# Own x tiles, a third c buffer and a decay clip on ScalarE in a two-layer recurrent kernel

**Trace summary.** How to read it: one execution, slowest core, us unless ns; L and a number is a source line. 1 busy time by engine, 2 the same in 40 slices (tenths; PEclk the granted TensorE clock), 3 DMA queues, 4 the chain that set the end, 5 groups by cost and what they waited for, 6 DMA issues and landing times.

```text
span 1008.2 us, 11771 instructions; the slowest of 8 cores (997.3 to 1008.2 us)
## 1 busy us (share of the span) xinstructions
PE 804.1 (80%) x3865; PEld 377.6 (37%) x3936; DVE 685.3 (68%) x1141; ACT 642.3 (64%) x821; POOL 96.3 (10%) x118
## 2 busy tenths in 40 slices
PE   1475569899798899877999999989999998176760
PEld 1352224444344444332454444435544443142320
DVE  5748669833695388969431688873238888859994
ACT  5679779956688676866496445647754565165651
POOL 0025300010200000101100001110000111000000
PEclk9999889999999999999899999989999999589885
DMA  8994169689987148673400013340003465203222
GB/s 246 346 340 150 63 173 323 202 250 307 303 248 208 43 85 175 110 152 74 115 1 1 11 21 64 62 75 21 1 1 15 49 64 55 40 1 20 22 21 21
DMA packets 41739, 112.93 MB, mean 112 GB/s; under 512 B 4240, under 2 KB 19344, under 8 KB 40400
## 3 DMA queue, kind: packets, MB, share of 16 engines
q1 hardware_dynamic: 31664, 84.91, 27.7%
q0 software_dynamic: 10016, 27.27, 18.1%
HBM read 94.34 MB, written 17.83 MB: 111 GB/s over the span
## 4 chain that ended last, share of the span: by engine, by line
PE 43%; issue 21%; ACT 17%; DMA 7%; DVE 7%; SPq 2%; POOL 1%; DVEq 0%; ACTq 0%; POOLq 0%
PE ps L394 15%; PE ps L430 12%; PE ps L404 10%; PE ps L492 3%; DMA w1f<-w1p 2%; DMA stage<-w2p 2%; ACT stage L1016 2%; DMA stage<-l1p 2%; ACT hq L1022 2%; ACT absdump L951 1%; SPq L282 1%; ACT x1n L1082 1%; ACT xslot L1090 1%; ACT w1f L1016 1%; ACT x1n L1074 1%
## 5 line engine op out<-in xcount | busy, mean ns | idle before, releaser
L430 PE MATMUL ps<-xslot,l1q 128*128 128x512 bf16 x1005 | 237.7, 393 | 44.1 <-ACT l_gt L1181 20.6
L394 PE MATMUL ps<-xslot,w1q 128*128 128x512 bf16 x994 | 241.4, 396 | 16.5 <-ACT hq L1022 8.0
L404 PE MATMUL ps<-hq,w2q 128*128 128x512 bf16 x751 | 168.5, 379 | 0.8
L430 PEld LDWEIGHTS ps<-xslot,l1q 128*128 128x128 fp8e4 x1024 | 100.5, 101 | 175.7 <-issue 69.4
L394 PEld LDWEIGHTS ps<-xslot,w1q 128*128 128x128 fp8e4 x1024 | 101.1, 101 | 135.6 <-issue 36.1
L1022 ACT ACTIVATE hq<-ps,vp 128x512 bf16<-128x512 f32 x128 | 87.7, 693 | 65.0 <-PE ps L394 64.8
L404 PEld LDWEIGHTS ps<-hq,w2q 128*128 128x128 fp8e4 x768 | 75.1, 98 | 90.8 <-issue 0.3
L1174 ACT ACTIVATE l_al<-l_al 128x512 f32<-128x512 f32 x32 | 20.2, 630 | 123.1 <-DVE l_al L745 123.1
L1215 POOL DMA_DIRECT2D outT<-l_c x32 | 28.2, 881 | 575.1 <-DVE l_c L779 575.1
L1016 ACT ACTIVATE stage<-stage,scl 128x1024 int32<-128x1024 f32 x51 | 57.3, 1142 | 26.0 <-DMA stage<-w2p 20.3
L492 PE MATMUL ps<-hq,w2q 128*128 128x512 bf16 x251 | 57.0, 387 | 4.1 <-DVE w2q L704 3.8
(11 more groups left out here) (208 smaller groups left out, 1236.6 us busy)
## 6 DMA issues: line engine op xcount, KB each, us to landing
stage<-w2p SPq DMA_DIRECT2D x58, 512.0 KB, 6.8
w1f<-w1p SPq DMA_DIRECT2D x8, 2048.0 KB, 40.3
w1f<-l1p SPq DMA_DIRECT2D x29, 512.0 KB, 10.4
stage<-l1p SPq DMA_DIRECT2D x25, 512.0 KB, 6.5
outT<-l_c POOLq DMA_DIRECT2D x33, 256.0 KB, 5.7
xtile<-x SPq DMA_DIRECT2D x16, 512.0 KB, 14.8
xring<-xT POOLq DMA_DIRECT2D x27, 256.0 KB, 4.5
outT<-xring POOLq DMA_DIRECT2D x27, 256.0 KB, 6.0
```

Source lines behind the costliest of these rows:

```text
L394: m = e.matmul(bank(b), w1q[p][:, c * 128:(c + 1) * 128], X[g][:, c, :], start=(c == 0), stop=(c == DC - 1))
L404: m = e.matmul(bank(b), w2q[j][:, c * 128:(c + 1) * 128], hq[j][:], start=(j == 0), stop=(j == J - 1))
L430: m = e.matmul(bank(w), l1q[4 * c + w][:, d * 128:(d + 1) * 128], src[:, d, :], start=(d == 0), stop=(d == DC - 1))
```

**Timings so far.**

| What | Value |
|---|---|
| time, median of 3 runs | 1014.67 us (1011.4 to 1033.9) |
| profiled execution, time and span | 1009.71 us and 1008.2 us |
| TensorE matmul, VectorE, ScalarE, GpSimd busy | 80%, 68%, 64%, 10% |
| VectorE in the last five of 40 slices, tenths | 5, 9, 9, 9, 4 |
| TensorE in the last five slices, tenths | 7, 6, 7, 6, 0 |
| chain of waits: TensorE, issue, ScalarE, DMA, VectorE | 43%, 21%, 17%, 7%, 7% |
| ScalarE scaling of one weight block (L1016, 128x1024) | 1142 ns, 51 times |
| result of a block to the output (L1215) | 256 KB, 5.7 us from issue to landing |

**Reference program.**

```python
# x: (8, 2048, 1024); a ternary weight is clip(round(w / mean|w|), -1, 1) * scale
xn = layernorm(x)
# layer 0: a shifted mix and a 64-wide linear recurrence, gated by a feed-forward
s = recurrence(k, v of the mixed xn) @ output_w.T
g = silu(gelu(xn @ tern(W1).T + b1) @ tern(W2).T + b2)        # 1024 -> 4096 -> 1024
x = x + s * g
# layer 1: inputs rounded to 8 bits, ternary projections dt, b, c and f
xn = layernorm(x)
dt = clip(softplus(bitlinear(xn, W_dt)), 0.001, 1.0)
b_t, c_t = clip(bitlinear(xn, W_x), -5, 5)
alpha = exp(clip(dt * A, -10, 0))
prefix = cumprod(alpha)
h = prefix * cumsum(dt * b_t / prefix_shift)
x = x + h * tanh(c_t) * silu(xn @ tern(weight).T)
```

**Modification.** The last two x tiles of the epilogue (30, 31) get buffers of their own, loaded before the loop of group 3, and the scaled tiles of the last norm move to another place. The blocks of the last group rotate over three c buffers in place of two, and their alpha over two buffers; in that group the clip of dt * A at -10 is done on ScalarE, as Relu(z * a + 10) followed by Exp(x - 10). The very last block is added to x in SBUF, in two halves, each stored by the sync queue. In the first loop eight ternary blocks in place of five are made ahead of it, and the weight scale is taken at piece 25 in place of 26. The eighth silu of the epilogue gate of a group stands ahead of the last tanh, its output product after the next group's first projection piece, and that piece waits for the c evacuation in place of the gate. TensorE's wait for the row of scales moves from the loop's start to the first block's fourth projection. Ahead of the last norm, the tail of the block before is split: its mask goes between the roundings, the rest after them.

```diff
+        xe = [at("xend%d" % k, Y + 2048 * k, [128, GW], F32) for k in range(2)]
...
-        SCALE_P, EARLY = 26, 5
+        SCALE_P, EARLY = 25, 8
+        def early_at(p):
+            n = p - SCALE_P - 1
+            return range(n, n + 1) if n < 4 else range(2 * n - 4, 2 * n - 2)
...
         def xk(i):
-            return i if i < 8 else (i - 8) % 3
+            return i if i < 8 else (i - 8) % 3 if i < 30 else i - 22
+        def ck(k):
+            return k % 2 if k < LG * DC else (k - LG * DC) % 3
+        def cb_(k):
+            return sg[1] if ck(k) == 2 else cbuf[ck(k)]
+        def al_(k):
+            return sg[0] if k > LG * DC and k % 2 else L["al"]
...
+            for j in range(2):
+                h = slice(256 * j, 256 * (j + 1))
+                e.dma_start(out=outT[D - 128:D, S - GW + 256 * j:S - GW + 256 * (j + 1)], in_=xrb(G * DC - 1)[:, h])._wait_ge(
+                    s_end, j + 1).then_inc(s_fin, 16)
...
+                    if c == 0 and w == 3:
+                        e.wait_ge(s_rrow, g + 1)
...
                     if g > 1 and p == 0:
-                        e.wait_ge(s_gate, (g - 1) * DC)
+                        e.wait_ge(s_ct, (g - 1) * DC)
                     ffn1(g, p)
+                    if g > 1 and p == 0:
+                        omm(g - 1, 7, 7)
...
-                e.wait_ge(s_rrow, g)
...
                 omm(g, 6, 6)
-                omm(g, 7, 7)
+                if g == LG:
+                    omm(g, 7, 7)
...
-                if k >= 2:
-                    e.wait_ge(s_acc[k % 2], 16 * (k // 2))
+                if c_cnt(k) > 16:
+                    e.wait_ge(s_acc[ck(k)], c_cnt(k) - 16)
...
-                e.tensor_scalar(L["al"][:], L["z"][:], aneg[:, c:c + 1], -10.0, Alu.mult, Alu.max)._wait_ge(s_ln, k + 1).then_inc(s_dA, 1)
+                if g < LG:
+                    e.tensor_scalar(L["al"][:], L["z"][:], aneg[:, c:c + 1], -10.0, Alu.mult, Alu.max)._wait_ge(s_ln, k + 1).then_inc(s_dA, 1)
...
+                if k < G * DC - 1:
+                    e.tensor_mul(cb[:], cb[:], L["gt"][:])._wait_ge(s_gate, k + 1).then_inc(s_y, 1)
+                    return
+                e.wait_ge(s_xst[xk(k)], xr_cnt(k))
+                for j in range(2):
+                    h = slice(256 * j, 256 * (j + 1))
+                    m2 = dv(e.tensor_mul(cb[:, h], cb[:, h], L["gt"][:, h])._wait_ge(s_gate, k + 1))
+                    e.tensor_add(xrb(k)[:, h], cb[:, h], xrb(k)[:, h])._wait_ge(s_c, m2).then_inc(s_end, 1)
...
                     ep(LG, 7, 7)
-                    l1_tail(LG - 1, DC - 1, rec_n)
                     last_norm()
                     last_quant(0)
                     for tt in range(1, TT):
                         last_quant(tt)
+                        if tt == 1:
+                            l1_mask(LG - 1, DC - 1)
                         last_q_back(tt - 1)
                     last_q_back(TT - 1)
+                    l1_y(LG - 1, DC - 1)
...
                     if g == 1 and p > SCALE_P:
-                        clip(32 + p - SCALE_P - 1)
+                        for b in early_at(p):
+                            clip(32 + b)
...
                         e.wait_ge(s_scd, 3)
-                        tern(32 + p - SCALE_P - 1)
+                        for b in early_at(p):
+                            tern(32 + b)
...
-                    e.activation(L["al"][:], L["al"][:], Act.Exp)._wait_ge(s_dA, k + 1).then_inc(s_alp, 1)
+                    if g < G:
+                        e.activation(al[:], al[:], Act.Exp)._wait_ge(s_dA, k + 1).then_inc(s_alp, 1)
+                    else:
+                        e.wait_ge(s_y, max(k - 1, LG * DC))
+                        e.activation(al[:], L["z"][:], Act.Relu, scale=aneg[:, s:s + 1], bias=c_p10)._wait_ge(s_ln, k + 1).then_inc(s_dA, 1)
+                        e.activation(al[:], al[:], Act.Exp, bias=c_m10)._wait_ge(s_dA, k + 1).then_inc(s_alp, 1)
...
+                    if g < G and s == DC - 1:
+                        silu(g, 7, 5)
+                    e.activation(cb_(k)[:], cb_(k)[:], Act.Tanh, bias=bx[:, 8 + s:9 + s])._wait_ge(s_ct, k + 1).then_inc(s_tanh, 1)
...
-                if g < G:
-                    silu(g, 7, 5)
...
+                if i >= 30:
+                    e.wait_ge(s_td, J + 32)
...
+                if g == LG - 1:
+                    xload(30)
+                    xload(31)
```

More of the change, by code:

```diff
@@ L100, in build_core @@
         LG = G - 1
-        xsl = [at("xsl%d" % k, Y + 4096 * k, [128, D], F32) for k in range(2)]
+        xsl = [w1all[:].rearrange("p (u c) -> p u c", c=1024)[:, 6 + 2 * k:8 + 2 * k, 0:512] for k in range(2)]
         xnl = [at("xnl%d" % k, ZU + 4096 * k, [128, D], BF16) for k in range(2)]
@@ L148, in build_core @@
         c_eps, c_m23, zero = sm[:, 40:41], sm[:, 41:42], sm[:, 42:43]
+        c_p10, c_m10 = sm[:, 43:44], sm[:, 44:45]
         WN = ("w1", "w2", "dt", "x", "f")
@@ L170, in build_core @@
         s_spill, s_xback = sem("xn_spilled"), sem("xn_back")
-        s_xr, s_xst = [sem("xr_in%d" % k) for k in range(8)], [sem("x1_out%d" % k) for k in range(8)]
-        s_acc = [sem("y_added%d" % k) for k in range(2)]
+        s_xr, s_xst = [sem("xr_in%d" % k) for k in range(10)], [sem("x1_out%d" % k) for k in range(10)]
+        s_acc = [sem("y_added%d" % k) for k in range(3)]
+        s_end, s_fin = sem("last_sum"), sem("last_out")
         s_a0, s_d0, s_su, s_ow = sem("act_setup"), sem("dve_setup"), sem("setup_mm"), sem("ow_cast")
@@ L193, in build_core @@
         s_v, s_h, s_abv, s_abh, s_y = sem("v_made"), sem("h_scan"), sem("abs_v"), sem("abs_h"), sem("y_made")
+        s_mk = sem("mask")
         s_c = sem("dve_chain")
@@ L261, in xk, with c_cnt @@
         def xk(i):
-            return i if i < 8 else (i - 8) % 3
+            return i if i < 8 else (i - 8) % 3 if i < 30 else i - 22
         def xrb(i):
-            return xr[xk(i)] if xk(i) < 3 else L[("z", "bu", "v", "c0", "h")[i - 3]]
+            return xr[xk(i)] if xk(i) < 3 else L[("z", "bu", "v", "c0", "h")[i - 3]] if i < 8 else xe[i - 30]
         def xr_cnt(i):
             return 16 * len([q for q in range(i + 1) if xk(q) == xk(i)])
+        def ck(k):
+            return k % 2 if k < LG * DC else (k - LG * DC) % 3
+        def c_cnt(k):
+            return 16 * len([q for q in range(k + 1) if ck(q) == ck(k)])
+        def cb_(k):
+            return sg[1] if ck(k) == 2 else cbuf[ck(k)]
+        def al_(k):
+            return sg[0] if k > LG * DC and k % 2 else L["al"]
         def sgb(i):
@@ L329, in _ @@
                 e.dma_start(out=stage(k), in_=like(src, k)).then_inc(s_S[k], 16)
+            for j in range(2):
+                h = slice(256 * j, 256 * (j + 1))
+                e.dma_start(out=outT[D - 128:D, S - GW + 256 * j:S - GW + 256 * (j + 1)], in_=xrb(G * DC - 1)[:, h])._wait_ge(
+                    s_end, j + 1).then_inc(s_fin, 16)
+            e.wait_ge(s_fin, 32)
         @blk.tensor
@@ L566, in _ @@
             e.memset(c_m23, M23)
+            e.memset(c_p10, 10.0)
+            e.memset(c_m10, -10.0)
             e.memset(zero, 0.0)
@@ L729, in l1_evac @@
                 k = g * DC + c
-                cb = cbuf[k % 2]
+                cb = cb_(k)
                 if k:
@@ L736, in l1_evac @@
                 n = dv(e.tensor_scalar(L["bu"][:], L["bu"][:], bx[:, c:c + 1], 5.0, Alu.add, Alu.min)._wait_ge(s_bt, k + 1))
-                if k >= 2:
-                    e.wait_ge(s_acc[k % 2], 16 * (k // 2))
+                if c_cnt(k) > 16:
+                    e.wait_ge(s_acc[ck(k)], c_cnt(k) - 16)
+                elif k >= LG * DC:
+                    e.wait_ge(s_x1, G * DC)
                 e.scalar_tensor_tensor(cb[:], bank(2), wscl["x"], rrow[:], Alu.mult, Alu.mult)._wait_ge(s_l1, 4 * k + 3).then_inc(s_ct, 1)
@@ L744, in l1_rec_a @@
                 k = g * DC + c
-                e.tensor_scalar(L["al"][:], L["z"][:], aneg[:, c:c + 1], -10.0, Alu.mult, Alu.max)._wait_ge(s_ln, k + 1).then_inc(s_dA, 1)
+                if g < LG:
+                    e.tensor_scalar(L["al"][:], L["z"][:], aneg[:, c:c + 1], -10.0, Alu.mult, Alu.max)._wait_ge(s_ln, k + 1).then_inc(s_dA, 1)
+                else:
+                    e.wait_ge(s_ln, k + 1)
                 e.wait_ge(s_c, n)
@@ L751, in l1_rec_b, with l1_mask @@
                 e.wait_ge(s_c, n)
-                e.tensor_mul(L["v"][:], L["al"][:], L["bu"][:])._wait_ge(s_alp, k + 1).then_inc(s_v, 1)
+                e.tensor_mul(L["v"][:], al_(k)[:], L["bu"][:])._wait_ge(s_alp, k + 1).then_inc(s_v, 1)
                 if k:
                     e.wait_ge(s_y, k)
-                e.tensor_tensor_scan(L["h"][:], L["al"][:], L["v"][:], hcar[:, c:c + 1] if g else 0.0, Alu.mult, Alu.add)._wait_ge(
+                e.tensor_tensor_scan(L["h"][:], al_(k)[:], L["v"][:], hcar[:, c:c + 1] if g else 0.0, Alu.mult, Alu.add)._wait_ge(
                     s_v, k + 1).then_inc(s_h, 1)
```

(58 more changed lines are left out.)

**Effect.** The kernel now needs 2.4% less time.

The changed kernel takes 988.41 us (median of 4 runs, 987.38 to 989.76). Its ratio to the kernel before is 0.9758, with a 95% interval of 0.972 to 0.9795, or 24.5 us of the 1012.9 us that this comparison gives the kernel before. The profiled execution took 987.38 us. Executions that fell into a slower state of the chip, such as the one of 1033.9 us before, are left out of every ratio.

The account below looks back on a forecast made before the run. VectorE was taken to set the pace in the last group, with the largest gain ahead of it. Gains of 3 + 1.5 + 2.5 + 6 + 5 + 2 + 2 = 22 us gave 992 us, between 982 and 1003.

Parts of the forecast that it names:

- the ending: End of kernel: last block added in SBUF, two direct stores replace GpSimd issue and accumulating transfer; 2.5 us net.
- The way into the last norm: Ahead of the last group: preloaded x tiles and earlier silu end the add near 856, tail fills normalization gaps; 6 us.
- The last group: Last group, VectorE setting the pace: clip moved to ScalarE, 3 us over seven periods; third c buffer, about 1.5 us.
- The wait for an accumulating transfer: Last group: a third c buffer removes the one visible wait for an accumulating transfer, about 1.5 us.
- The two passages: Before groups 2 and 3: earlier silu removes TensorE's 3.26 us idle, but transposes need casts; 2.5 us each, 5 in all.
- The later wait for the row of scales: TensorE's scale wait, placed later, gives some 0.7 us three times, 2 us.
- the three blocks fewer in the first loop: First loop: three fewer ternary blocks, 1.14 us of ScalarE each, 3 us less 1 us for fuller projections before it.

**Why the prediction was right, and where its terms were not.**

The prediction was 992 us, from a sum of 22 us, and the kernel took 988.41, which is 24.5 us less than before by the ratio of 0.9758. The total is right, but two of its terms missed in opposite directions, one by 5.6 us and one by over 4, so that it came out this close is in part luck.

The largest part of the measured gain, and the main cause, is the ending: 8.1 us. Before, GpSimd issued the accumulating transfer of the last block, waited until it had landed, and only then began a closing drain of 7.53 us, after which the program ended. In the changed kernel the last block is added in SBUF and stored by the sync queue, GpSimd is through one block earlier, and its drain of 7.45 us runs beside the last block: from the end of the last block's product with h to the end of the program it takes 6.09 us in place of 14.17. With only the ending put back the kernel took 995.59 us, and this stage 14.18 us. That it is the drain and not the shorter way of the data is shown by the kernel before with nothing but GpSimd's last waits moved to the sync queue: the same transfers, and the last stage shrank from 14.17 to 10.18 us (ratio 0.995, 0.993 to 0.9971). The other 4 us come with the last transfer's issue leaving GpSimd: on the slowest cores the drain begins 6.8 us behind the end of that product before and 1.7 us ahead of it after. The Trainium skill, "VectorE: DVE Perf Modes", section "The DRAIN you can't avoid", tells two kinds of DRAIN apart, the flush behind each VectorE instruction and those around a kernel, constant at about 12 ns on all engines. The one in which GpSimd leaves this program's block is neither, at 7,452 to 9,168 ns; the measurement decides.

1. The ending was put at 2.5 us, from the issue and the landing of the last transfer. This is the step that failed most. The drain was not in the sum: the profile's page doesn't count it as busy time, and the chain of waits ends with the issue of the last transfer at 995.6 us and names nothing in the 12.6 us behind it. The span ran 8.3 us past the landing of that transfer, and this could have been seen.

2. The way into the last norm was put at 6 us, and it gave 4.9 (23.67 to 18.76 us from the last evacuation of the third loop to the first statistics). On the slowest core of each kernel it gave 5.9 (24.66 to 18.76). The mechanism is the one foreseen, preloaded tiles and a tail that no longer stands ahead of the statistics: with the late loads and the tail put back the kernel took 995.01 us and this stretch 25.28 us.

3. The last group was put at 4.5 us, in two terms. A block takes 11.02 us in place of 11.52, less by what the clip took on VectorE (0.48 us), as forecast; no run put the clip back alone. The first block got 0.4 us longer (9.53 to 9.94), since in it VectorE waits for the two ScalarE steps, one after another, with nothing else to do. The wait for an accumulating transfer cost 1.5 us on the slowest core, but stood on three of the eight cores only, and is gone. The median gained 2.5 us between the blocks and 0.9 in the last one, the slowest core 4.2.

4. The two passages, from the last block of one loop to the first of the next, into groups 2 and 3 were put at 2.5 us each, for an idle time of TensorE that an earlier silu removes. They gave 0.3 and 0.4. TensorE does begin earlier: the second projection piece of group 3 is ready 3.4 us sooner. But then it waits 3.5 us, on every core, for the casts that the first transposes need, and at the fifth piece the median gain is 0.4 us and soon zero. The prediction named the casts, behind VectorE's tail and two epilogue adds, and allowed half of the idle time for them. It left out two things. One is that the early silu, which waits 1.34 us for an epilogue add and takes 0.69 us, stands ahead of ScalarE's steps for that tail: counted from the first evacuation of the loop's last block, these start 1.2 us later than before on a core at full clock (14.3 against 13.1 us), and the transposes 0.7 us later (23.5 us, against 22.8 on two cores before). The other is the clock, which decides how long a passage is in either kernel. In the passage into group 3 the granted clock was 1.00 throughout on some cores, and on the others it fell to 0.50 (1.2 GHz, where the loop had run at 2.4) while TensorE stood idle or shortly behind it: before, at the idle time ahead of the output product, and after, at the one ahead of the transposes. These rows show the whole passage on two cores before (the number behind the busy times is the granted clock):

```profile
651.50:740.00 88.50, 81.17 (x451) 40.00 (x459) 36.43 (x78) 58.59 (x76) 6.18 (x10) 0.96 0.15 31
653.40:739.10 85.70, 78.81 (x460) 39.36 (x459) 36.48 (x78) 58.82 (x76) 6.18 (x10) 1.00 0.18 34
```

and on two cores after:

```profile
648.00:736.50 88.50, 81.33 (x451) 40.37 (x458) 36.48 (x77) 58.41 (x76) 7.25 (x12) 0.96 0.17 36
649.10:734.70 85.60, 79.05 (x459) 39.11 (x458) 36.39 (x76) 58.32 (x75) 7.25 (x12) 1.00 0.17 38
```

At the same clock the passage into group 3 is as long after as before. With a mean of 1.00 it took 85.60, 85.65 and 86.39 us on three cores before and 85.68 on one after; with 0.98, 87.29 on one before and 87.34 to 87.37 on five after; with 0.96, 88.29 to 88.49 on four before and 88.45 and 88.50 on two after. So the 0.4 us of the median is the clock's mix over the cores, and the idle time that was removed gave nothing there. For the passage into group 2 no core before kept a clock of 1.00, so this can't be told apart in the same way.

With VectorE's two epilogue adds placed ahead of its tail the wait ahead of the transposes was 1.5 to 1.8 us, the clock stayed at 1.00 in the passage into group 3 on all eight cores, and it took 84.69 to 85.00 us. Of the 2.4 us that its median lost, some 0.7 are the shorter wait (85.68 to 84.94 at the same clock, the first of them from one core) and the rest the clock that did not fall. The kernel took 985.41 us, a ratio of 0.9746, whose interval overlaps that of the change. The wait that remained on the slowest core, 1.78 us, was for a late x tile. That the clock fell after an idle time and rose again under work agrees with the Trainium skill, "TensorE: Matmul & The Clock Gate", section "What's actually happening", which has the clock follow how busy the engine has been.

5. The later wait for the row of scales was put at 0.7 us three times, and the three blocks fewer in the first loop at 2 us. Ahead of the second and third loops the later wait falls into the passages of point 4. For the first loop the two parts of the change depend on each other, as ScalarE writes the row behind the ternary blocks that it makes ahead of the loop. The table has TensorE's idle time at the entry of the loop, and the length of the first projection and the first loop together (us, median of the eight cores):

```
                                            idle   projection and loop
wait at the start, five blocks (before)     2.60                193.72
wait moved, five blocks                     0.98                191.37
wait at the start, eight blocks             4.56                193.41
wait moved, eight blocks (the change)       1.90                188.68
```

Runs with the same code there differ by about 1 us (187.9 to 189.1 for the last row). The moved wait alone gives 2.4 us, the three blocks alone 0.3, and both together 5.0. So the later wait was mis-sized for the first loop, at 0.7 us where it took 1.6 us from TensorE's idle time with five blocks and 2.7 with eight: the copy of the row takes 0.58 us, but what TensorE waits for is the queue in front of it on ScalarE. The blocks moved out of the loop took 6.4 us from it and put 2.9 us on the projection; the forecast had 3 and 1.

**What to carry to other kernels.**

Look at what runs between the landing of the last transfer and the end of the span, and on which engine; let an engine with a long closing drain finish early, and give the last store to another queue. When a wait of the busiest engine is taken away, follow that engine to its next wait before counting the gain, and compare stages between cores that had the same granted clock: here the clock alone made one passage 85.6 or 88.4 us long. What is moved ahead on one engine to remove a wait delays what it passes. A wait for a small result costs what stands in front of it in its engine's queue, not what the result itself takes.

**What the runs showed of the hardware that was not expected.**

GpSimd's closing drain, begun after its transfers had landed, took 7.53 us before and 7.45 us after, the same on all cores of a kernel, and 8.46 to 9.17 us when it began together with the issue of an accumulating transfer. In the changed kernel it still sets the end: it ends at 985.5 us, 2 us after the last store has landed.
